# Normalising the patch embedding on ScalarE and VectorE in wider operations

**Profile.** One profiled execution on the slowest core, in us unless ns is written; L12 is line 12 of the kernel. 1 busy time (PEld: TensorE's weight loads), 2 busy tenths in 40 slices (PEclk: granted clock), 3 DMA queues, 4 the chain that ended last, 5 costly groups with the idle time before them and its releaser, 6 DMA issues.

```text
span 1023.8 us, 21951 instructions
## 1 busy us (share of the span) xinstructions
PE 876.8 (86%) x7066; PEld 761.6 (74%) x7066; DVE 694.3 (68%) x1624; ACT 557.8 (54%) x932; POOL 351.7 (34%) x379
## 2 busy tenths in 40 slices
PE   6997999958999998629999868999999618998992
PEld 6986888847888777518888657998998616887982
DVE  5999666634666666516787536888888624887885
ACT  4533344436888788524445356777777216555550
POOL 0112000044555556400332235666667400232331
PEclk9998999978999999869999979999999758999996
DMA  7583777374355554244766654355552026565651
GB/s 287 190 301 109 276 263 260 132 219 103 92 156 158 154 154 110 94 144 120 277 236 242 217 156 93 101 146 141 147 140 77 24 95 254 186 235 199 242 188 37
DMA packets 114478, 172.88 MB, mean 169 GB/s; under 512 B 61984, under 2 KB 72544, under 8 KB 109536
## 3 DMA queue, kind: packets, MB, share of 16 engines
q1 hardware_dynamic: 92256, 119.29, 37.1%
q0 software_dynamic: 10944, 32.52, 9.1%
q10 hardware_dynamic: 11200, 20.12, 6.4%
HBM read 94.21 MB, written 40.85 MB: 132 GB/s over the span
## 4 chain that ended last, share of the span: by engine, by line
PE 20%; issue 15%; POOL 5%; DVE 4%; DMA 4%; ACT 3%; SPq 2%; POOLq 2%; ACTq 1%; DVEq 0%
PE at_po L1291 2%; DMA ff_x<-x 2%; POOL out L1528 2%; SPq L825 2%; PE at_pt L1271 1%; POOLq L1516 1%; PE at_sc L1225 1%; POOL ff_el L519 1%; POOL mo_rstd L1586 1%; DMA all_kb<-at_ks 1%; PE at_sc L1234 1%; PE ff_hid L85 1%; PE at_sc L1227 1%; PE at_sc L1226 1%; DMA h<-at_out 1%
## 5 line engine op out<-in xcount | busy, mean ns | idle before, releaser
L948 POOL TENSOR_TENSOR at_el<-at_ee,at_eh 128x768 f16<-128x768 f32 x64 | 105.6, 1650 | 153.0 <-ACT at_vt L1002 79.5
L559 ACT ACTIVATE ff_g<-ff_hid,ff_bias 128x512 f32<-128x512 f32 x96 | 66.2, 690 | 111.0 <-PE ff_hid L89 111.0
L1123 DVE TENSOR_REDUCE at_mx<-at_sc 128x12 fp32r<-128x768 f32 x64 | 61.3, 957 | 39.7 <-PE at_sc L1227 38.2
L605 DVE CAST ff_gh<-ff_g 128x512 fp32r<-128x512 f32 x96 | 48.4, 504 | 57.7 <-ACT ff_g L559 57.5
L1291 PE MATMUL at_po<-all_vb,at_et 128*128 128x68 bf16 x1920 | 71.6, 195 | 14.2 <-DVE at_ot L1131 7.8
L1291 PEld LDWEIGHTS at_po<-all_vb,at_et 128*128 128x128 f16 x1920 | 64.7, 98 | 24.7 <-issue 22.1
L1225 PE MATMUL at_sc<-all_kb,all_q 128*128 128x256 f32 x192 | 61.0, 318 | 24.7 <-DMA all_kb<-at_ks 12.0
L607 DVE TENSOR_TENSOR ff_gl<-ff_g,ff_gh 128x512 fp32r<-128x512 f32 x96 | 79.6, 829 | 3.3
L929 POOL TENSOR_TENSOR all_vb<-at_vt,at_one 64x576 bf16<-64x576 bf16 x64 | 73.1, 1141 | 3.7 <-ACT at_vt L1002 1.2
L1622 ACT ACTIVATE mo_g<-mo_hid,mo_w 128x512 f32<-128x512 f32 x60 | 41.1, 685 | 58.7 <-PE mo_hid L89 49.7
L1036 ACT ACTIVATE at_ee<-at_sc 128x768 f32<-128x768 f32 x64 | 51.9, 811 | 34.9 <-PE at_sc L1234 34.6
(11 more groups left out here) (281 smaller groups left out, 2859.6 us busy)
## 6 DMA issues: line engine op xcount, KB each, us to landing
mo_w<-expert_first SPq DMA_DIRECT2D x10, 1539.0 KB, 6.4
mo_w<-expert_second SPq DMA_DIRECT2D x10, 1248.0 KB, 8.8
ff_x<-x SPq DMA_DIRECT2D x16, 768.0 KB, 6.4
all_q<-at_ks SPq DMA_DIRECT2D x92, 128.0 KB, 3.5
all_kb<-at_ks SPq DMA_DIRECT2D x348, 32.0 KB, 2.0
pe_raw<-patches SPq DMA_DIRECT2D x7, 1536.0 KB, 7.0
at_res<-x ACTq DMA_DIRECT2D x12, 768.0 KB, 8.2
x<-pe_out POOLq DMA_DIRECT2D x8, 768.0 KB, 3.9
```

The source lines that it names most:

```text
L559: nc.scalar.activation(g[:, n % HB], hid[n % HB][:], ACT.Gelu_apprx_tanh, bias=bias[:, f:f + 1]).then_inc(s_g, 1)
L948: nc.gpsimd.tensor_tensor(el[:, j % 2], ee[:, j % 2], eh[:, j % 2], ALU.subtract).then_inc(s_el, 1)
L1123: nc.vector.tensor_reduce(mx[:], s3, AX.X, ALU.max).then_inc(s_mx, 1)
```

**Starting point.**

- median of 3 runs: 1026.01 us (1025.65 to 1031.66)
- the profiled execution: own time, span: 1025.66 us, 1023.8 us
- PE busy: 876.8 us, 86%
- DVE busy: 694.3 us, 68%
- ACT busy: 557.8 us, 54%
- POOL busy: 351.7 us, 34%
- chain that ended last: PE 20%, issue 15%, POOL 5%, DVE 4%, DMA 4%, ACT 3%

**Computes.**

```python
xp = input.reshape(B, C, H // P, P, W // P, P)
x = jnp.einsum('bchpwq,dcpq->bhwd', xp, patch_w) + patch_b
x = x.reshape(B, -1, D)
x = _layernorm(x, ln_g, ln_b)      # (x - m) * rsqrt(v + eps) * g + b
x = x + _sinusoidal_pe(N, D)
...
x = ff(x); x = sparse_attn(x); x = x + identity; x = ff(x) + x
...
h = _layernorm(h + attn(h)); h = _layernorm(h + mixture_of_experts(h))
```

**Patch.** ScalarE now forms z = rstd * y - mean * rstd for each block, with a scale and a bias per token. VectorE computes the bias of that (`shift`), and applies the scale row and the position rows to two blocks at a time, in two operations for each pair. VectorE's `finish(t - 1)` moves into `normalize(t)`, between the variance and the shift.

```diff
+    shift = m.sb("shift", [P, BLK], F32)
...
+    s_shift, s_zg = m.sem("mean_shift"), m.sem("scaled")
...
+        def centre(t):
+
+            act.wait_ge(s_shift, t + 1)
+            need(act, s_x0, BLK * t)
+            for b in range(BLK):
+                nc.scalar.activation(z[:, b], y[:, b], ACT.Identity, bias=shift[:, b:b + 1],
+                                     scale=rstd[:, b:b + 1]).then_inc(s_z, 1)
+
         def duplicate(t):
...
             if not (isinstance(t, int) and not 1 <= t <= NT):
+                centre(t - 1)
                 duplicate(t - 1)
...
         def normalize(t, u):
             dve.wait_ge(s_emb, BLK * t + BLK)
+            need(dve, s_z, BLK * t)
             nc.vector.tensor_tensor(y[:], emb[u][:, :, 0:D],
...
             nc.vector.tensor_scalar(ve[:], mv[:, :, 1], EPS, None, ALU.add).then_inc(s_ve, 1)
-            for b in range(BLK):
-                nc.vector.scalar_tensor_tensor(out=z[:, b], in0=y[:, b], scalar=mv[:, b, 0:1], in1=cst[:, 1],
-                                               op0=ALU.subtract, op1=ALU.mult).then_inc(s_z, 1)
+            if not (isinstance(t, int) and t == 0):
+                finish(t - 1, 1 - u)
             dve.wait_ge(s_rs, t + 1)
+            nc.vector.scalar_tensor_tensor(out=shift[:], in0=mv[:, :, 0], scalar=-1.0, in1=rstd[:], op0=ALU.mult,
+                                           op1=ALU.mult).then_inc(s_shift, 1)
             need(dve, s_tr, 2 * t)
-            for b in range(BLK):
-                dve.wait_ge(s_z, BLK * t + b + 1)
-                nc.vector.scalar_tensor_tensor(out=x0[:, b, 0:D], in0=z[:, b], scalar=rstd[:, b:b + 1],
-                                               in1=cst[:, 2], op0=ALU.mult, op1=ALU.add).then_inc(s_x0, 1)
+            for h in range(2):
+                dve.wait_ge(s_z, BLK * t + 2 * h + 2)
+                two = slice(2 * h, 2 * h + 2)
+                gain, bias = (cst[:, k].unsqueeze(1).broadcast_to([P, 2, D]) for k in (1, 2))
+                nc.vector.tensor_tensor(z[:, two], z[:, two], gain, ALU.mult).then_inc(s_zg, 1)
+                dve.wait_ge(s_zg, 2 * t + h + 1)
+                nc.vector.tensor_tensor(x0[:, two, 0:D], z[:, two], bias, ALU.add).then_inc(s_x0, 2)
...
-            if not (isinstance(t, int) and t == 0):
+            if isinstance(t, int) and t == NT:
                 finish(t - 1, 1 - u)
```

**Forecast.** VectorE was taken to set the patch embedding's pace. A first-tile loss of about 1.8 us and seven of 0.65 delay the last transposes some 6.5 us, lasting to the end: 1026.0 + 6.5 = 1032.5 us, range 1028.5 to 1037.0.

**After the run.** Change in run time: +0.6%.

| | before | after |
|---|---|---|
| median | 1028.28 us (20 runs) | 1033.90 us (20 runs) |
| ratio, 95% interval | | 1.006, 1.0041 to 1.0079 |
| the profiled execution: own time, span | 1025.66 us, 1023.8 us | 1029.52 us, 1027.7 us |
| PE, DVE, ACT busy | 876.8, 694.3, 557.8 us | 870.7, 690.0, 572.2 us |

The changed kernel is slower by 0.6%, 4 to 8 us. VectorE's busy time fell by 4.3 us and the kernel still lost, so the loss is waiting, not work. Three stretches of the kernel after answer to the earlier trace rows; the columns are the same.

What follows compares the result with a forecast made beforehand.

Steps and rivals of the forecast that it cites:

- The work saved: Patch embedding, VectorE: operations removed (1.40 + 1.41 us) against those added (2.20 us) and shift (0.17 us) gain 0.4 us per tile.
- four wide operations: Patch embedding, VectorE: the added 128x384 operations, near 0.55 us each, 2.20 us per tile.
- The round trip, put at 1.0 us: Patch embedding, each tile: VectorE idles while ScalarE does two activations with two handovers, estimated at 1.0 us.
- the tile: Patch embedding: new tail of 3.47 us against 2.81, so +0.65 us per tile after the first.
- the part from the shift to the next split: VectorE's new tail per tile: shift 0.17, round trip 1.0, wide operations 2.2, add waits 0.1; 3.47 us.
- the two old sets: Patch embedding, VectorE: the removed two sets of four 128x192 operations, 1.40 + 1.41 us per tile.
- The wait of an add for its own multiply: Patch embedding, VectorE: each add waits for the multiply's write, about 0.05 us, twice per tile.
- First tile: Start of the patch embedding: no subtractions to hide GpSimd's rstd, so it loses about 1.8 us.
- The prediction's guess that the clock survives: TensorE in the patch embedding: slack per tile grows by about 0.6 us, thought too little to cost its clock.

**Why the prediction was right, and which of its terms were too small.**

**The cause.** The prediction said that VectorE sets the pace in the patch stage, and that handing the normalisation to ScalarE turns finished back-to-back work into a round trip that VectorE waits out. The trace after shows that wait in all eight tiles, 8.7 us in total (1.05 to 1.14 us each), and 1.2 us for GpSimd's rstd in the first tile, where no output subtractions exist to hide it. With a third of a later split, 1.22 us of VectorE work, put into the wait, the kernel took 1027.95 us, a ratio of 1.0011 (0.9992 to 1.0030) to the kernel before, in place of 1.006 (1.0041 to 1.0079). With the wait taken out, all operations kept and the norm left out of the result, it took 1025.85 us, 0.9989 (0.9969 to 1.0009). With the output subtractions moved alone, the kernel before took 1025.59 us, 0.9983 (0.9963 to 1.0004). With the shift and the round trip added to that, it took 1036.06 us, 0.89% more than the kernel before. So the main cause of the slowdown is VectorE's bare wait for ScalarE; the wider operations, ScalarE's added 14.9 us and the moved subtractions are not.

**Direction and size.** Predicted were 1032.5 us from 1026.0, 6.5 us more; measured were 1033.9 from 1028.3, an increase of 0.41 to 0.79% by the interval, and 6.5 us (0.63%) lies within it.

**The work saved.** The prediction put four wide operations at 0.55 us each from a 128x384 subtraction elsewhere in the kernel. They took 0.555 and 0.558 us. The Trainium skill, page "VectorE: DVE Perf Modes", section "The TRN2 errata", has an fp32 addition of two tensors at (N + 151) / 0.96 ns, which by estimate is 557 ns at N = 384; the trace agrees. Work and shift together gained 3.3 us in eight tiles, 0.41 per tile, as forecast (0.4).

**The round trip, put at 1.0 us, was 1.05 to 1.14.** One activation of 128x192 took 0.538 us, longer than a copy of 128x256 (0.406 us), though it has fewer elements. Four took 1.87 us, so one more adds 0.44 us. The Trainium skill, page "ScalarE: Activation LUTs", section "What ACT_TABLE_LOAD costs", gives 186 ns + 0.833 N and about 93 ns for each operand that is read per partition; with scale and bias both such operands that is by estimate 532 ns at N = 192, and the trace agrees. By that rule the per-partition scale and bias, two times 93 of the 532 ns, are what makes so small an activation dear; no run here varies them alone.

**A step that was too small: the tile.** Predicted was +0.65 us; the five middle tiles took 11.24 us in place of 10.47, so +0.77. By the starts of VectorE's operations in these tiles, the part from the shift to the next split takes 3.60 us, predicted 3.47, and the two old sets took 2.85, predicted 2.81. Of the 0.13 us, 0.08 lie between the start of the shift and the multiply (1.25 us, predicted 1.17): the longer round trip. The four wide operations, from the first multiply to the next split, took 2.34 us, predicted 2.30. The wait of an add for its own multiply was put at 0.05 us and is 0.10, as the add starts 0.66 us after the multiply; but the next, independent multiply starts 0.48 us after the add, 0.08 before the add ends, so the two nearly cancel.

**A step that was missing: the end of the stage.** Before, ScalarE's copy of the last features ran under the output subtractions, which came last. Now the subtractions come first and the copy stands alone ahead of the last transposes: from the variance step of the last tile to the transposes it takes 5.65 us in place of 4.29. With the subtractions moved alone this stretch took 4.73 us, so the copy's share is 0.44; the other 0.92 comes with the round trip and the wide operations, for which the prediction had 0.65 in this tile too.

**The sum.** First tile +2.1 us (predicted 1.8), middle tiles 5 x 0.77, the seventh +0.7, the end +1.4: 8.0 us against the predicted 6.5, whose own terms add up to 6.35 (1.8 and seven times 0.65). The profiled run after shows 6.5 at the start of the next stage, because its first tile began 1.5 us earlier; that agreement of 6.5 with 6.5 is partly luck.

**To the end of the kernel.** TensorE goes on to the next stage in order, so the delay passes on: its first matmul came 6.5 us later, and the medians differ by 5.6 us. In the two profiled runs the first matmul for attention scores still comes 6.5 us later (231.1 instead of 224.6 us), the first one of the experts 2.8 us later (847.5 instead of 844.7), and the spans differ by 3.9 us. Whether this shrinking belongs to the change or to the spread of single runs, two traces do not show; the interval of the times, 4 to 8 us, admits a delay that lasts in full and one that shrinks.

**TensorE's clock.** TensorE waited 1.4 to 1.6 us ahead of the transposes in each of the middle tiles of the kernel after, and the granted clock stayed at 1.00, the 2.4 GHz level, from 20 to 90 us. The prediction's guess that the clock survives held.

**What to carry to other kernels.**

Moving work off the busiest engine helps only if that engine has something to do until the result comes back. Count the round trip (the handover, the first piece on the other engine, the handover back) against the work saved: here 1.1 us of waiting bought 0.4 us of work per tile. If the offload is wanted, put an independent piece of the busy engine's own work between the request and the use; a 1.22 us piece covered the wait here and brought the time back to that of the kernel before.

**What the runs showed of the hardware that had not been expected.**

An operation of VectorE that waits for the write of the one just before it starts later than one that does not: for 128x384 in fp32 0.66 us from start to start, against 0.48 us for an independent one, while the operation itself takes 0.56. The difference of 0.18 us is, by estimate, what a chained pair could give back if an independent operation stood between its two halves; no run here tried that.

In the kernel before with the round trip added, TensorE's granted clock fell inside the stage. Five stretches of it (start and end, length, then busy us and instructions of PE, PEld, DVE, ACT and POOL, then the granted clock, the DMA share and GB/s):

```profile
30.00:40.00 10.00, 7.89 (x72) 7.75 (x71) 8.59 (x24) 5.22 (x10) 1.88 (x2) 1.00 0.64 238
40.00:50.00 10.00, 7.63 (x67) 7.32 (x66) 8.52 (x24) 4.27 (x9) 1.78 (x2) 1.00 0.61 227
50.00:60.00 10.00, 10.00 (x76) 10.00 (x77) 8.64 (x23) 5.35 (x9) 1.76 (x2) 0.83 0.43 166
60.00:70.00 10.00, 8.69 (x76) 8.35 (x75) 9.66 (x24) 4.31 (x7) 1.04 (x1) 1.00 0.64 233
70.00:80.00 10.00, 7.85 (x57) 7.71 (x56) 8.60 (x22) 6.08 (x10) 1.59 (x2) 0.83 1.01 362
```

After TensorE had been busy for 7.9 and 7.6 of 10 us the mean granted clock of the next stretch was 0.83, so part of it ran at the lower of the two levels, 1.2 GHz. It was 0.83 again after a stretch with 8.7 us busy, while in the kernel after stretches with 8.3 us busy were followed by 1.00; so these rows do not tell when the clock falls. It cost nothing here, as VectorE set the pace: its tiles took 11.8 us throughout, and VectorE never waited for TensorE in them.
